# The masks of the first four groups: GpSimd makes them instead of VectorE

## What was changed

GpSimd gets a `mask_of` of its own for groups 0 to 3, placed after its constants and before its first scatter, with the semaphore `mask_by_pool`. VectorE's four calls for these groups are gone; its `mask_done` now counts from group 4. The readers of a mask and the loads of `adj` pick the semaphore by the group.

```diff
+    M_POOL = 4
...
+        def wait_mask(eng, g):
+
+            if g < M_POOL:
+                wait(eng, mask_by_pool, g + 1)
+            else:
+                eng.wait_ge(mask_done, g - M_POOL + 1)
...
             def load_adj(g):
-                wait(sp, mask_done, g - A + 1)
+                wait_mask(sp, g - A)
...
+            def mask_of(g):
+                pool.wait_ge(adj_in[g % A], g // A * 16 + 16)
+                wait(pool, z_done, g - 1)
+                nc.gpsimd.tensor_scalar(mask[:, g % 2, :], adj_s[:, g % A, :], 0, NEG_BIG, ALU.is_le, ALU.mult)\
+                    .then_inc(mask_by_pool, 1)
+
+            for g in range(M_POOL):
+                mask_of(g)
...
-                pe.wait_ge(mask_done, g + 1)
+                wait_mask(pe, g)
...
             normalised(0)
             x_variance(1)
-            mask_of(0)
             x_statistics(2)
...
             root_1(2)
-            mask_of(1)
             root_2(2)
             negated(0)
...
             x_statistics(4)
-            mask_of(2)
             root_1(3)
-            mask_of(3)
             root_2(3)
```

More of the change, by code:

```diff
@@ L243, in gnn_moe_kernel @@
         w12_lo_done = sem("w12_lo_done")
+        mask_by_pool = sem("mask_by_pool")
         mask_done = sem("mask_done")
```

## The computation

```python
def _L0_gnn_ref(h, adj, W, a):
    Wh = jnp.matmul(h, W)
    s1 = jnp.einsum('bnf,f->bn', Wh, a[:Fout, 0])
    s2 = jnp.einsum('bnf,f->bn', Wh, a[Fout:, 0])
    e = jax.nn.leaky_relu(s1[:, :, None] + s2[:, None, :], negative_slope=0.2)
    masked = jnp.where(adj > 0, e, jnp.full_like(e, -9000000000000000.0))
    attention = jax.nn.softmax(masked, axis=2)
    return jax.nn.elu(jnp.matmul(attention, Wh))

def _L0_ffn_ref(x, gate_w, gate_b, w1, w2, w3):
    probs = jax.nn.softmax(jnp.einsum('bsd,de->bse', x, gate_w) + gate_b, axis=-1)
    top_probs, top_idx = jax.lax.top_k(probs, 2)
    top_probs = top_probs / jnp.sum(top_probs, axis=-1, keepdims=True)
    # dispatch: top_probs at the two chosen experts, 0 elsewhere
    hidden = jax.nn.silu(einsum(x, w1)) * einsum(x, w2)      # per expert
    return einsum(expert_out(hidden, w3), dispatch)

x = x + _L0_gnn_ref(_layernorm(x, axis=-1), adj, L0_gnn_W, L0_gnn_a)
x = x + _L0_ffn_ref(_layernorm(x, axis=-1), ...)
```

## Baseline

| what | value |
|---|---|
| median of 3 runs | 392.42 us (391.76 to 392.9) |
| the profiled execution: time, span | 391.94 us, 390.2 us |
| TensorE matmul busy | 354.1 us, 91% |
| VectorE busy | 319.0 us, 82% |
| ScalarE busy | 264.2 us, 68% |
| GpSimd busy | 270.3 us, 69% |
| mean granted TensorE clock | 0.967 |
| chain that ended last, by engine | PE 56%, DVE 4% |

### Its profile

How to read it: one execution, slowest core, us unless ns; L and a number is a source line. 1 busy time by engine, 2 the same in 40 slices (tenths; PEclk the granted TensorE clock), 3 DMA queues, 4 the chain that set the end, 5 groups by cost and what they waited for, 6 DMA issues and landing times.

```text
span 390.2 us, 11362 instructions
## 1 busy us (share of the span) xinstructions
PE 354.1 (91%) x2518; PEld 295.7 (76%) x2518; DVE 319.0 (82%) x1584; ACT 264.2 (68%) x842; POOL 270.3 (69%) x286
## 2 busy tenths in 40 slices
PE   6899899999999879899999999999999999999900
PEld 2677777788778746688888888888888888888800
DVE  4999999999998864798777777777766988888862
ACT  2698898999899763455555555555577777777700
POOL 2006777777777777777777777777777777777770
PEclk9999999999999995999999999999999999999965
DMA  7991643553222364445434433333377375756653
GB/s 211 306 234 44 183 148 101 147 159 100 79 81 92 90 177 118 107 130 138 112 86 114 112 107 104 92 102 100 96 276 245 102 228 158 222 155 190 196 170 108
DMA packets 69121, 55.80 MB, mean 143 GB/s; under 512 B 9240, under 2 KB 62624, under 8 KB 69058
## 3 DMA queue, kind: packets, MB, share of 16 engines
q1 hardware_dynamic: 60386, 38.09, 35.8%
q0 software_dynamic: 8672, 17.00, 13.0%
HBM read 32.73 MB, written 23.29 MB: 144 GB/s over the span
## 4 chain that ended last, share of the span: by engine, by line
PE 56%; DVE 4%; issue 2%; POOL 1%; DMA 1%; ACT 1%; POOLq 0%; DVEq 0%; SPq 0%; ACTq 0%
PE bank L749 26%; PE bank L718 17%; PE bank L740 8%; PE bank L730 4%; POOL expert_results L544 1%; PE bank L654 1%; DMA work<-expert_results 1%; DVE x_all L1334 1%; DMA expert_results<-y,dest 1%; DVE top_i L1256 0%; DVE logits_of L1240 0%; PE bank L638 0%; DVE x_stats L1152 0%; POOLq L91 0%; ACT L1088 0%
## 5 line engine op out<-in xcount | busy, mean ns | idle before, releaser
L533 POOL DMA_INDIRECT dispatched_rows<-x_all,pos x128 | 127.8, 998 | 66.2 <-issue 36.9
L544 POOL DMA_INDIRECT expert_results<-y,dest x143 | 140.5, 982 | 43.6 <-issue 33.9
L749 PE MATMUL bank<-w_split,xT_hi 128*128 x286 | 126.1, 441 | 0.2 <-DVE xT_lo L1367 0.2
L958 ACT ACTIVATE silu<-bank,rows 128x256 f32<-128x256 f32 x143 | 67.9, 475 | 73.4 <-PE bank L749 73.4
L1347 DVE SCALAR_TENSOR_TENSOR hid<-bank,rows,silu 128x256 f32<-128x256 f32 x143 | 69.1, 483 | 43.5 <-ACT silu L958 38.3
L718 PE MATMUL bank<-w3s,hidT 128*128 x572 | 88.9, 278 | 1.3 <-DVE end_i L1562 1.2
L718 PEld LDWEIGHTS bank<-w3s,hidT 128*128 128x128 f32 x572 | 75.2, 191 | 15.8 <-issue 3.5
L749 PEld LDWEIGHTS bank<-w_split,xT_hi 128*128 128x128 f32 x286 | 54.7, 191 | 7.2 <-issue 0.7
L749 PE MATMUL bank<-w_split,xT_lo 128*128 x143 | 57.1, 399 | 0.0
L740 PE MATMUL bank<-ident,hid 128*128 128x128 f32 x286 | 54.8, 274 | 0.0
L1334 DVE SCALAR_TENSOR_TENSOR x_all<-work,gate,x_all 128x128 f32<-128x128 f32 x128 | 38.2, 345 | 8.0 <-DMA work<-expert_results 7.8
(11 more groups left out here) (157 smaller groups left out, 611.8 us busy)
## 6 DMA issues: line engine op xcount, KB each, us to landing
rows<-dispatched_rows SPq DMA_DIRECT2D x143, 65.5 KB
work<-expert_results SPq DMA_DIRECT2D x14, 512.0 KB, 4.1
x_all<-in_x SPq DMA_DIRECT2D x16, 256.0 KB, 4.5
work<-in_adj SPq DMA_DIRECT2D x16, 256.0 KB, 3.9
w_raw<-in_L_ffn_w SPq DMA_DIRECT2D x32, 128.0 KB
out<-x_all SPq DMA_DIRECT2D x7, 512.0 KB
expert_results<-y,dest POOLq DMA_INDIRECT x143, 2.3
w3s<-in_L_ffn_w SPq DMA_DIRECT2D x16, 128.0 KB
```

Source lines behind the costliest of these rows:

```text
L533: nc.gpsimd.indirect_dma_start(out=rows_dram, out_offset=bass.IndirectOffsetOnAxis(ap=pos[:, g, k, q:q + 1].bitcast(U32), axis=0), in_=x_a ...
L544: nc.gpsimd.indirect_dma_start(out=result_dram, out_offset=bass.IndirectOffsetOnAxis(ap=dest[:, n:n + 1].bitcast(U32), axis=0), in_=y_at(n ...
L749: last = nc.tensor.matmul(mlp_ps[n % 2][:, :], rows_part[:, n % 2, :], w[:, w_part:w_part + 2 * H], start=(k == 0), stop=(k == 2))
L958: nc.scalar.activation(silu[:, n % 2, :], mlp_ps[n % 2][:, 0:H], ACT.Silu, scale=rows_at(n, RSTD, RSTD + 1)).then_inc(silu_done, 1)
```

## Measured

The edit hardly moved the run time (+0.34%).

| | before | after |
|---|---|---|
| median of 13 runs | 392.42 us (391.7 to 392.9) | 393.37 us (392.87 to 394.68) |
| profiled execution: span | 390.2 us | 391.4 us |
| mean granted TensorE clock | 0.967 | 0.967 |

The changed kernel is slower: ratio 1.0034, 95% interval 1.0025 to 1.0044, that is 1.3 us (1.0 to 1.7). The forecast was 391.6 us and its range ended at 392.9 us.

What follows compares the result with a forecast made beforehand. VectorE was taken to bound the attention layer and the experts' TensorE chain to set the end. Of 1.3 us taken off VectorE 0.8 us was kept: 392.4 - 0.8 = 391.6 us, range 390.6 to 392.9 us.

Steps and rivals of the forecast that it cites:

- VectorE is relieved of 1.3 us, 0.8 of them survive, and are carried to the end: Attention layer: four mask instructions leave VectorE, 0.33 us each; 0.8 us kept at 34 us, carried to the experts' tiles.
- The masks go to an engine that stands idle, and TensorE's chain sets the end: Start and end: GpSimd idles 27.49 us before its scatter at 30.37 us, scatters not pushed back; experts' TensorE chain sets end.
- GpSimd makes a mask in an estimated 1.2 us: Start: four times GpSimd's 0.29 us for a 128 x 128 operation; all four masks done near 20 us.
- The strongest way to the other side: the operation is slow, or slows VectorE: Start: first mask product waits past 13.09 us, pipeline late by some 1.5 us, 393.9 us; chance of slower 0.14.

## Review

### Why the prediction was wrong

**The main cause.** GpSimd is back to back from its first scatter at 30.4 us to its last, which starts at 380.0 us, and its queue sets the end. The changed program holds `tensor_scalar` instructions for GpSimd, which the one before does not, and in it each of GpSimd's 143 result scatters takes 983 instead of 974 ns (medians). 143 x 9 ns = 1.3 us; the row itself grew by 1.12 us, of 1.2 us by which the span grew. With four such instructions of two columns each added to the kernel before, and nothing else, it was slower by 1.6 us (0.9 to 2.2) with scatters of 984 ns; with four iota instructions in their place it kept its time (ratio 1.0001) and its 972 ns; with an unused semaphore added it did too. From the start of the first result scatter to that of the last it is 184.0 to 184.9 us in the five traces with the instruction, and 182.5 to 182.8 us in the six without. Why is not shown. The runs tell the kind of instruction from its number, its place and its length, and no more. It need not even be an effect of executing it: in the kernels that hold it, a memset of GpSimd at 0.4 us takes 98 to 99 ns instead of 118 to 120 and one at 1.2 us takes 213 to 216 instead of 195 to 197, before the first `tensor_scalar` of the execution has run. That the last stretch depends on it one to one is shown by 0.96 us of iotas put into the row, which cost 0.9 us (0.2 to 1.7).

**"VectorE is relieved of 1.3 us, 0.8 of them survive, and are carried to the end."** Right in size. With the relief and no `tensor_scalar` on GpSimd (memsets in their place, the mask of these groups left out) the kernel was 1.1 us (0.4 to 1.9) faster. The forecast's only term was confirmed; the sum lacked others. The way to the end was told wrong, over a saturated VectorE and TensorE's chain of experts' products: GpSimd's queue sets the end. In the trace of that kernel its first scatter came only 0.17 us earlier than before (30.20 against 30.37 us) and its last 1.3 us earlier (378.7 against 380.0 us), so the gain is shown by the time, and its way is not.

**"The masks go to an engine that stands idle, and TensorE's chain sets the end."** This is the step that failed. With it the sum put at nothing what the move does to GpSimd's later work, and that was the largest term: 1.1 us in the row of result scatters by the traces, 1.6 us (0.9 to 2.2) by the timed runs with four tiny instructions. The 27.49 us of idling are true for the 30 us around the change; the same engine has no gap over 0.3 us in the 350 us that follow. I looked at the waits of the stretch where the work was put, not at what its engine does for the rest of the kernel. The chain of waits, with 56% on TensorE, led away from it: it was read as if the experts' products set the end, while its last links before the final DMAs are six scatters of GpSimd. Where TensorE stood was of little weight: in the changed kernel its mask product was 2.2 us later at 73.23 us after the granted clock had been 0.57 on average from 68 to 72 us and 0.50, the 1.2 GHz level, between 69 and 71 us, and when the relief was combined with short `tensor_scalar` instructions there was no such fall; both were slower than before, by 1.3 and 0.9 us.

**"GpSimd makes a mask in an estimated 1.2 us."** It took 1.92 us, 4.9 times VectorE's 0.395 us. The step from a 128 x 128 operation to one four times as wide, on another kind of instruction and from integers, was too bold, though nothing waited for the masks.

**"The strongest way to the other side: the operation is slow, or slows VectorE."** Half of it happened. The product with the first mask did not wait for the mask, which was finished at 8.04 us; it started at 13.62 us instead of 13.09. But VectorE was held up: one of its normalising instructions lasted 790 ns with GpSimd's mask beside it, against a median of 344. The four instructions of group 0 took 1.22 instead of 1.11 us and those of group 1 took 1.53 instead of 1.08 us (first two rows before, the others after):

```profile
9.05 1.11 DVE L1198 TENSOR_SCALAR h<-x_all,rstd,shift 128x128 f32<-128x128 f32 x4
12.80 1.08 DVE L1198 TENSOR_SCALAR h<-x_all,rstd,shift 128x128 f32<-128x128 f32 x4
...
9.47 1.22 DVE L1216 TENSOR_SCALAR h<-x_all,rstd,shift 128x128 f32<-128x128 f32 x4
13.32 1.53 DVE L1216 TENSOR_SCALAR h<-x_all,rstd,shift 128x128 f32<-128x128 f32 x4
...
L1216 DVE TENSOR_SCALAR h<-x_all,rstd,shift x12: 316/344/790, 9.5 to 18.1; 128x128 f32<-128x128 f32 x12
```

The Trainium skill, "SBUF — State Buffer", section "Who interferes with whom", says that VectorE and GpSimd share a pair of ports, that VectorE's `tensor_scalar` can take both pairs, and that whoever comes second is blocked for the whole of the other's instruction. In group 0 the trace agrees: two VectorE instructions started at 9.47 and 9.73 us, while GpSimd was making a mask until 10.04 us, lasted 650 and 456 ns and ended at 10.12 and 10.19 us, just after it. In group 1 it does not: the instruction of 790 ns started first, at 14.06 us against 14.16 us for the mask, was the one that took longer all the same, by 0.45 us, and ended at 14.85 us, 1.2 us before the mask was done. With GpSimd held back until the normalisation was done the longest was 347 ns.

What the hold-ups cost the kernel is not settled. On VectorE they took 0.11 + 0.45 = 0.56 us. Without them the kernel was still slower than before, by 0.9 us (0.4 to 1.5), which is 0.4 us less than the changed kernel's loss of 1.3 us (1.0 to 1.7) and within the intervals. GpSimd's full masks on top of VectorE's cost 2.8 us (1.8 to 3.8, from four runs), 1.2 us more than the four tiny instructions. But this is not the price of the hold-ups: in the traced executions 0.8 us of it lies in the row of result scatters, from 198 us on (184.9 against 184.1 us), where a few scatters of up to 1272 ns stand, and the kernel without the hold-ups has such a row too (184.7 us). Why it does is open. The terms 1.6 - 1.1 us and at most the 0.56 us of VectorE make 0.5 to 1.1 us, against the 1.3 us (1.0 to 1.7) measured; no term is known to better than half a microsecond.

**What one profile can't say.** The eight warming products at the start took 3.27 us before and 3.60 us after, with the same start and before any mask, and 3.59 to 3.60 us in three kernels that leave the masks alone; the difference is more than the 0.24 us between the two first scatters. The first scatter of three kernels that differ from the one before only in an unused semaphore, four iotas at the start or ten iotas 160 us later came at 31.3, 31.3 and 30.8 us, against 30.4 us. The start had to be judged by timed runs, the scatters' duration could be read from the trace.

### What to carry to other kernels

Before work is given to an idle engine, look at that engine over the whole kernel: one that waits 27 us at the start and is then back to back to the end is the bottleneck, whatever its mean share (here 69%) and the chain of waits say, and the gaps between its instructions, all of them 0.3 us, are how it is recognised. Compare the minimum and median durations of instructions that a change did not touch; a shift of 1% in the minimum, times their number, was the largest term here (1.1 us by the traces). It belonged to the program as a whole and not to the time after the new instruction, so the comparison starts at the first instruction of the trace. If a kernel scatters through GpSimd to its end, try a move of elementwise work to it with a few tiny instructions of the same kind first.

### What was not expected of the hardware

- In a program that holds `tensor_scalar` for GpSimd (int32 to bfloat16, 512, 16 or 2 columns), each of 143 indirect DMAs with a bounds check takes 982 ns at least instead of 971 or 972, in all five kernels with it against all six without. The 128 indirect DMAs without a bounds check in the same kernels keep their minimum of 954 or 955 ns. Adding `iota` or `memset` instructions had no such effect (971 ns).
- The same programs differ from GpSimd's first instructions on, while the first `tensor_scalar` starts at 2.95 us at the earliest: a memset of 128 x 1 takes 98 to 99 instead of 118 to 120 ns, one of 128 x 128 takes 213 to 216 instead of 195 to 197 ns.
- `tensor_scalar` of 128 x 512, int32 to bfloat16, takes 1.92 us on GpSimd and 0.395 us on VectorE; four of 128 x 2 in a row take 1.16 us on GpSimd, where four `iota` of the same size take 0.44 us.
- One VectorE `tensor_scalar` of 128 x 128 lasted 790 ns beside GpSimd's mask, against a median of 344 ns, although it had started 0.10 us before it.
